# Input rows read features first, the mean moved into the down weights, the deviation onto the scores, and more buffers in the expert stage

## The diff under test

The host also hands over `x_t`, each group's rows with features first, and one array `W_up` that holds the transposed W_uk, W_uq and W_uv side by side. The kernel loads `x_t` straight into the layout in which the rows were turned before, unnormalised, and splits it. The mean of W_dq over its 512 input features is taken out of W_dq once, by a matmul with a matrix of 1/512 and a subtraction. The reciprocal deviation of each token multiplies its scores in the operation that adds the mask. The token-first rows are still loaded, for their statistics alone. In the prologue loads and folds stand in another order, with the output folds between the others. In the expert stage rows, indices and results have two buffers per place; the gather of a pair starts one pair earlier, the wait for the earlier scatter moves from VectorE's scaling to GpSimd's next scatter, and the loops take two pairs per turn.

```diff
-            sp.dma_start(cst[:, :], consts)...
-            sp.dma_start(xin[:, :, :], x[0:GB]...)...
-            sp.dma_start(ctxT0[:, :, :], ctx[0]...)...
-            sp.dma_start(wkvc_r[:, :, :], W_kvc...)...
-            load_down()
+            sp.dma_start(wkvc_r[:, :, :], W_kvc...)...
+            sp.dma_start(ctxT0[:, :, :], ctx[0]...)...
+            load_down()
+            sp.dma_start(xT, x_t[0].rearrange("(c p) t -> p c t", p=P)).then_inc(xt_in, 16)
+            sp.dma_start(cst[:, :], consts)...
             load_small()
             load_up(0)
             load_rope()
+            load_out(0)
+            sp.dma_start(xin[:, :, :], x[0:GB]...)...
             for i in range(1, NQ):
                 load_up(i)
-            for i in range(NQ):
                 load_out(i)
...
             def load_context(u, r, k):
-                wait_filled(sp, u, "x1", r)
+                sp.wait_ge(x_split, k + 1)
...
+            def rows_turned(g):
+                k, n = U_BODY.earlier("lg", g)
+                hold(sp, filled[k], n)
+                sp.wait_ge(x_split, g + 1)
+                load_turned(g + 1)
...
             # TensorE
-            def rows(u, r, gn, name):
-                pe.wait_ge(ln1_done, gn + 1)
-                turn_in(u, r, name, xn)
-            def queries(u, r):
-                for name in ("x0", "x1"):
-                    wait_drained(pe, u, name, r)
+            def queries(u, r, gn):
+                pe.wait_ge(x_split, gn + 1)
...
+            for c in range(DC):
+                ins = pe.matmul(o[:, 0:2 * P], share[:, :], wdq_r[:, c, :], start=(c == 0), stop=(c == DC - 1))
...
             # ScalarE
-            def rows(u, r, name):
-                i = int(name[1])
-                hi(u, name, r, flat(aT_hi[:, 2 * i:2 * i + 2, :]))
+            def rows(gn, g):
+                if g is not None:
+                    act.wait_ge(score_ready, g * (GB * NQ) + (NQ + 1))
+                act.wait_ge(xt_in, gn * 16 + 16)
+                act.activation(flat(aT_hi[:, :, :]), flat(xT), ACT.Copy).then_inc(hi_done, 1)
...
             # VectorE
-            def norm_in(gn):
-                dve.wait_ge(rstd1_ready, gn + 1)
-                for s in range(GB):
-                    ins = dve.tensor_scalar(xn[:, s, :], xin[:, s, :], mv1[:, s, 0:1], rstd1[:, s:s + 1],
-                                            ALU.subtract, ALU.mult)
-                ins.then_inc(ln1_done, 1)
...
-                dve.tensor_tensor(probs[:, hs, :], S_BANK[c]..., outside[s]..., ALU.add).then_inc(masked, 1)
+                dve.wait_ge(rstd1_ready, g + 1)
+                dve.scalar_tensor_tensor(out=probs[:, hs, :], in0=S_BANK[c]...,
+                                         scalar=rstd1[:, bass.ds(g * GB + s, 1)],
+                                         in1=outside[s]...,
+                                         op0=ALU.mult, op1=ALU.add).then_inc(masked, 1)
...
-            def turned(hs, u, r, name):
-                i = int(name[1])
-                lo(hs, u, name, r, flat(aT_lo[:, 2 * i:2 * i + 2, :]), flat(aT_hi[:, 2 * i:2 * i + 2, :]))
+            def rows_low(hs, r):
+                dve.wait_ge(hi_done, hs.done("x", r))
+                dve.tensor_tensor(flat(aT_lo[:, :, :]), flat(xT), flat(aT_hi[:, :, :]).bitcast(F32), ALU.subtract)\
+                    .then_inc(x_split, 1)
...
+            o = wait_filled(dve, u, "wm", 0)
+            dve.tensor_tensor(wdq_r[:, :, :], wdq_r[:, :, :], o[:, 0:2 * P].unsqueeze(1).to_broadcast([P, DC, 2 * P]),
+                              ALU.subtract).then_inc(wdq_centred, 1)
...
             # expert stage: VectorE's scaling
-                    dve.wait_ge(y_added[s], n * 16)
-                    dve.tensor_scalar(ysb[s][:, :], Y_BANK[s][:, :], ...)
+                    wait(dve, y_added[s], n * 16 - 16)
+                    dve.tensor_scalar(ysb[s][k][:, :], Y_BANK[s][:, :], ...)
...
             # expert stage: GpSimd
-            def gather_next(i):
+            def gather_next(i, k):
                 for s in range(2):
-                    pick(i * 2 + (4 + s), s, i * 16 + 32)
+                    pick(i * 2 + (4 + s), s, k, i + 1)
                 for s in range(2):
-                    pool.wait_ge(xt_full[s], i + 2)
-                    fetch(s, i * 2 + (s + 5))
+                    fetch(s, k, i * 16 + 32, i * 2 + 6)
...
                     pool.wait_ge(ids_ready[s], n)
                     pool.wait_ge(y_done[s], n)
+                    pool.wait_ge(y_added[s], n * 16)
                     hold(pool, y_added[1 - s], other)
```

More of the change, by code:

```diff
@@ L53 @@
 PAIRS = TILES // 2
+assert PAIRS % 2 == 0
 WI = 2 * DC * 2 * M
@@ L133 @@
 OWN_KINDS = ("pt", "pv", "xt", "lg", "rk")
[L135 to L140, removed]
+PRO_NAMES = """kv wm qc kvc wa0 wa1 qr00 qr01 wa2 wa3 krt wb0 qt00 qr10 wb1 qt01 qr11 wb2 qt10 wb3 wa4
+    qt11 wa5 wa6 wa7 wb4 qa0 wb5 qa1 wb6 wb7 wa8 wa9 wa10 wa11 wb8 qa2 wb9 qa3 wb10 qa4 wb11 qa5 wa12 wa13
+    wa14 wa15 wb12 qa6 wb13 qa7 wb14 wb15""".split()
+PRO_SPLITS = """wkvc ctx x wdq kv qc kvc wqr0 wqr1 wa0 wa1 wa2 wa3 krt wb0 qt00 wb1 qt01 wb2 qt10 wb3 wa4
+    qt11 wa5 wa6 wa7 wb4 qa0 wb5 qa1 wb6 wb7 wa8 wa9 wa10 wa11 wb8 qa2 wb9 qa3 wb10 qa4 wb11 qa5 wa12 wa13
+    wa14 wa15 wb12 qa6 wb13 qa7 wb14 wb15""".split()
 LAST_NAMES = [n for n in BODY_NAMES if n[:2] in OWN_KINDS]
@@ L333, in xattn_moe_program @@
                       .rearrange("p (e t) -> p e t", e=E) for i in range(2))
-        xg = [sb(f"xg{s}", [P, D], F32) for s in range(2)]
+        xg = [[sb(f"xg{s}{k}", [P, D], F32) for k in range(2)] for s in range(2)]
         xgT_hi = [sb(f"xgT_hi{s}", [P, DC, P], F32R) for s in range(2)]
@@ L358, in xattn_moe_program @@
         ctx_split = sem("ctx_split")
+        xt_in = sem("xt_in")
+        x_split = sem("x_split")
+        share_ready = sem("share_ready")
+        wdq_centred = sem("wdq_centred")
         w_up = [sem(f"w_up{i}") for i in range(NQ)]
-        w_uv = [sem(f"w_uv{i}") for i in range(NQ)]
         w_o = [sem(f"w_o{i}") for i in range(4)]
@@ L697, in absorbed, with absorbed_first @@
                 fill(u, f"qa{i}", ins)
+            def absorbed_first(i):
+                for h in (2 * i, 2 * i + 1):
+                    wait_drained(pe, U_PRO, f"wa{h}", 0)
+                absorbed(U_PRO, 0, i)
             def latents(u, r, gn, t_hi=aT_hi, t_lo=aT_lo):
@@ L834, in group @@
                 if more:
-                    queries(u, r)
+                    queries(u, r, g + 1)
                 sums(u, r, 0, 3)
@@ L885, in _ @@
             u = U_PRO
+            latents(u, 0, 0, cT_hi, cT_lo)
+            pe.wait_ge(share_ready, 1)
+            pe.wait_ge(w_dq, 16)
+            o = wait_free(pe, u, "wm", 0)
+            for c in range(DC):
+                ins = pe.matmul(o[:, 0:2 * P], share[:, :], wdq_r[:, c, :], start=(c == 0), stop=(c == DC - 1))
+            fill(u, "wm", ins)
+            wait_drained(pe, u, "wm", 0)
+            queries(u, 0, 0)
             pe.wait_ge(w_cst, 16)
[L887 to L890, removed]
             pe.wait_ge(w_small, 16 * N_SMALL)
@@ L901, in _ @@
             keys_turn(u, 0, 0)
-            fold_up(4)
+            fold_out(0)
             rotary_turn(u, 0, 0, 0, 0)
             rotary(u, 0, 1, 0)
-            fold_up(5)
+            fold_out(1)
             rotary_turn(u, 0, 0, 0, 1)
             rotary(u, 0, 1, 1)
-            fold_up(6)
+            fold_out(2)
             rotary_turn(u, 0, 0, 1, 0)
-            fold_up(7)
-            fold_up(8)
+            fold_out(3)
+            fold_up(4)
             rotary_turn(u, 0, 0, 1, 1)
[L913 to L924, removed]
+            for h in (5, 6, 7):
+                fold_up(h)
+            fold_out(4)
+            absorbed_first(0)
+            fold_out(5)
+            absorbed_first(1)
+            fold_out(6)
+            fold_out(7)
+            for h in (8, 9, 10, 11):
+                fold_up(h)
+            for i in (2, 3, 4, 5):
+                fold_out(i + 6)
+                absorbed_first(i)
+            for h in (12, 13, 14, 15):
+                fold_up(h)
+            for i in (6, 7):
+                fold_out(i + 6)
+                absorbed_first(i)
+            fold_out(14)
+            fold_out(15)
             pe.wait_ge(consts_ready, 3)
@@ L975, in turn_inner, with pair @@
                 ins.then_inc(it_full[s], 1)
-            def pair(i, wait_weights, first=False):
+            def pair(i, k, wait_weights, first=False):
                 up(i, wait_weights)
                 for s in range(2):
-                    turn_tokens(s, i + 2)
+                    turn_tokens(s, i + 2, 1 - k)
                 if not first:
@@ L987, in _ @@
             pe.wait_ge(map_ready, 1)
[L988 to L994, removed]
+            turn_tokens(0, 1, 0)
+            turn_tokens(1, 1, 0)
+            for i in range(E - EARLY + 1):
+                pair(i, i % 2, True, first=(i == 0))
```

(178 more changed lines are left out.)

88 lines of the change are left out of this document (36 added, 52 removed).

## What the kernel has to compute

```python
# attention: 16 heads of 128, 64 rotary features; q = layernorm(x)
kv_c = kv @ W_kvc                       # 512 -> 128
q_c  = q @ W_dq                         # 512 -> 192
q_nope, q_rope = q_c @ W_uq, rope(q_c @ W_qr)
k_nope, v, k_rope = kv_c @ W_uk, kv_c @ W_uv, rope(kv_c @ W_kr)
scores = (q_nope . k_nope + q_rope . k_rope) / sqrt(192)
scores = where(seg_id - 8 <= key <= seg_id, scores, -1e30)
x = x + (softmax(scores) @ v) @ W_o
# experts: 8, the best 2 of each token
xn = layernorm(x)
top_logits, top_idx = top_k(xn @ w_gate, 2)
x = x + sum over the 2 experts of softmax(top_logits) * ((silu(xn @ wi_0) * (xn @ wi_1)) @ wo)
# layernorm(x) = (x - mean) / sqrt(var + 1e-5), with no weight and no bias
```

## Where the time went without the edit

| | us |
|---|---|
| median of 3 runs | 1681.38 |
| lowest, highest | 1678.9, 1681.71 |
| profiled execution, its own time | 1690.58 |
| its span in the trace | 1688.8 |
| TensorE matmul busy | 1569.4 (93%) |
| TensorE weight load busy | 1369.7 (81%) |
| VectorE busy | 1169.5 (69%) |
| ScalarE busy | 752.9 (45%) |
| GpSimd busy | 488.8 (29%) |

### Its profile

How to read it: one execution, slowest core, us unless ns; L and a number is a source line. 1 busy time by engine, 2 the same in 40 slices (tenths; PEclk the granted TensorE clock), 3 DMA queues, 4 the chain that set the end, 5 groups by cost and what they waited for, 6 DMA issues and landing times. The chain is left out here.

```text
span 1688.8 us, 32505 instructions
## 1 busy us (share of the span) xinstructions
PE 1569.4 (93%) x9720; PEld 1369.7 (81%) x9721; DVE 1169.5 (69%) x2464; ACT 752.9 (45%) x2017; POOL 488.8 (29%) x655
## 2 busy tenths in 40 slices
PE   5999999999999999999999999999966999999993
PEld 4789898888989898898989888898945777778772
DVE  5767777776867777776767777686765655566652
ACT  3545353534435353544535353543524544444441
POOL 2112111221212112221211122121113555566653
PEclk9999999999999999999999999999987999999996
DMA  9010111001011100001011101100308555565654
GB/s 314 7 44 27 44 36 37 30 32 37 25 43 44 37 25 37 31 31 43 25 44 37 37 28 35 37 25 31 94 25 270 108 98 98 93 111 101 105 99 68
DMA packets 67237, 105.32 MB, mean 62 GB/s; under 512 B 8208, under 2 KB 32016, under 8 KB 67216
## 3 DMA queue, kind: packets, MB, share of 16 engines
q0 software_dynamic: 18928, 39.66, 13.1%
q1 hardware_dynamic: 48288, 65.40, 11.5%
HBM read 68.53 MB, written 36.50 MB: 62 GB/s over the span
## 5 line engine op out<-in xcount | busy, mean ns | idle before, releaser
L1019 ACT ACTIVATE probs<-probs,negmax 128x128 f32<-128x128 f32 x512 | 198.8, 391 | 95.2 <-DVE negmax L1282 95.2
L1003 ACT ACTIVATE tT_hi<-bank 128x512 fp32r<-128x512 f32 x256 | 150.7, 595 | 200.9 <-PE bank L758 159.0
L1809 POOL TENSOR_TENSOR rotc<-rotc,rots 128x256 f32<-128x256 f32 x64 | 47.4, 740 | 591.1 <-DVE rots L1326 591.1
L613 PE MATMUL bank<-Bo_hi,tT_hi 128*128 128x512 f32 x512 | 204.4, 399 | 0.2 <-DVE tT_lo L1239 0.2
L1239 DVE TENSOR_TENSOR tT_lo<-bank,tT_hi 128x512 fp32r<-128x512 f32 x256 | 174.6, 687 | 42.6 <-ACT tT_hi L1003 40.9
L615 PE MATMUL bank<-Bo_hi,tT_lo 128*128 128x512 f32 x512 | 202.0, 395 | 0.0
L614 PE MATMUL bank<-Bo_lo,tT_hi 128*128 128x512 f32 x512 | 201.8, 394 | 0.0
L1003 ACT ACTIVATE q_abs<-bank 128x512 fp32r<-128x512 f32 x160 | 95.7, 598 | 171.5 <-PE bank L695 119.5
L1904 POOL DMA_INDIRECT rows_out<-ysb,ids x72 | 130.5, 1812 | 84.7 <-issue 56.6
L1738 DVE TENSOR_SCALAR ysb<-bank,listed 128x512 f32<-128x512 f32 x72 | 54.0, 751 | 142.7 <-DMA rows_out<-ysb,ids 141.7
L614 PE MATMUL bank<-kvT_lo,q_abs 128*128 128x128 f32 x512 | 141.1, 276 | 0.0
(11 more groups left out here) (243 smaller groups left out, 4480.2 us busy)
## 6 DMA issues: line engine op xcount, KB each, us to landing
xin<-x SPq DMA_DIRECT2D x16, 512.0 KB, 4.3
x<-x SPq DMA_DIRECT2D x32, 256.0 KB, 2.7
rows_out<-x SPq DMA_DIRECT2D x32, 256.0 KB, 2.0
xn_rows<-xn SPq DMA_DIRECT2D x32, 256.0 KB, 2.0
wi<-L_ffn_wi SPq DMA_DIRECT2D x16, 512.0 KB, 4.6
xn<-ctx SPq DMA_DIRECT2D x15, 512.0 KB, 3.5
wo_r<-L_xattn_W_o SPq DMA_DIRECT2D x4, 1024.0 KB, 10.3
wos<-L_ffn_wo SPq DMA_DIRECT2D x8, 512.0 KB, 4.7
```

What stands on the lines that cost most here:

```text
L613: pe.matmul(o, l_hi, r_hi, start=start, stop=False, skip_group_check=True)
L1003: act.activation(dst, o[:, n0:n1], ACT.Copy).then_inc(hi_done, 1)
L1019: ins = act.activation(probs[:, h, :], probs[:, h, :], ACT.Exp, bias=negmax[:, h:h + 1], accum_out=rowsum[:, h:h + 1])
L1809: pool.tensor_tensor(c_[:, :, 0:h], c_[:, :, 0:h], s_[:, :, h:R], ALU.subtract).then_inc(rot_done, 1)
```

## Forecast, written ahead of the run

The prediction took TensorE to bound the kernel nearly everywhere and summed savings of 12.9 (loop), 3 (prologue) and 10 us (expert stage) to 26 us, giving 1655 us, with 1641 to 1668 us in 8 of 10 cases.

## Measured

Change in run time: -0.87%.

| | before | after |
|---|---|---|
| median of 9 runs, us | 1681.71 | 1665.6 |
| lowest, highest, us | 1678.9, 1686.27 | 1661.07, 1677.98 |
| ratio after to before, 95% interval | | 0.9913 (0.989 to 0.9936) |
| profiled execution: own time, span, us | 1690.58, 1688.8 | 1669.09, 1667.1 |

The changed kernel is 14.6 us faster by the ratio (0.0087 x 1681.71). The two profiled spans lie 21.7 us apart, since the profiled execution of before stands 8.9 us above its median and that of after 3.5 us above its own; so the spans say where time went, and the ratio says how much.

A forecast was written before the change was run, and what follows sets the result against it.

The forecast's parts named there:

- The loop, counted at 12.9 us: In the loop, TensorE loses eight transposes of input rows per group, 0.86 us, saving 12.9 us over 15 groups.
- VectorE's work in the loop, counted as no longer than before: In the loop, VectorE drops two normalisations per group, gains one subtraction, and scaling rides on the mask addition; nothing counted.
- The rival in which that operation reads PSUM at half the speed: In 16 groups, the fused mask addition surfaces about 3 us each: 48 us, about 1703 us; slower by over 0.2%: 0.05.
- The prologue, counted at 3 us less: In the prologue, context latents need only two loads and their split, while queries wait for centred weights; 3 us saved.
- The expert stage, counted at 10 us of waits gone: In the expert stage, two row buffers start gathers a pair earlier, two result buffers uncouple VectorE from scatters; 10 us saved.
- The end, counted at nothing as the last scatters were to stay: At the end of the expert stage, the transition and the last scatters stay, with no saving counted.

## Afterwards

### Why the prediction was right on the time and wrong on three of its steps

1665.6 us lies in the range of 1641 to 1668 us around 1655 us, and faster was the right side. Of the 26 us that were counted, 14.6 us came. That they were enough for the range is in part luck: between the two traces the prologue came out 6.4 us worse than counted, and the end, from the last turn of gathered rows on, counted at nothing, 5.1 us better.

**The main cause** of the gain is twofold. TensorE bounds the loop, and eight turns per group were taken off it: a group went from 75.09 to 74.38 us, which is 10.7 us in 15 groups; the longer prologue takes 3.4 us of that back, and with the attention part of the change alone the kernel was 7.1 us faster. And in the expert stage VectorE no longer waits for the scatter of the results: with one result buffer put back, and the two row buffers and the loops of two pairs kept, the kernel took 1680.14 us and its ratio to the kernel before was 0.9976, 4.0 us less, where the whole change has 0.9913, 14.6 us less. From 1285 to 1640 us VectorE's waits for scatters went from 125.6 us to 14.5 us by the change, and to 108.0 us with the one buffer put back.

**The loop, counted at 12.9 us: right in kind, a little too large.** The two places where the turns stood shrank by 0.86 us, just as counted; 0.15 us per group came back in small waits behind them, and 15 groups gave 10.7 us.

**VectorE's work in the loop, counted as no longer than before: held.** The mask addition with its scalar takes 748 ns instead of 689 ns, 0.5 us per group, and TensorE's waits for VectorE in 14 groups are 18.1 us instead of 18.0. The rival in which that operation reads PSUM at half the speed and makes the kernel slower is excluded by these times.

**The prologue, counted at 3 us less: wrong.** It took 3.4 us more. The prediction looked at its start, where TensorE's first matmul did move from 14.33 to 7.73 us, and gave the new order of the folds (the products of the up weights with each other) no price. That order puts the last four up folds right ahead of the query products that need them, and VectorE's 3.5 us of constants, statistics and masks between them. TensorE waited 3.47 us there, and the granted clock was 0.66 from 65 to 70 us behind it. With the constants and masks moved to an earlier idle time of VectorE and the statistics between two folds the loop started at 68.90 us instead of 73.32 us, 1.0 us earlier than before the change: a third of the 3 us counted. Executions differ here by more than that: the loop started at 72.8 to 75.8 us in the five traces with the new prologue as it is, and at 69.9 and 71.6 us in the two with the old one.

**The expert stage, counted at 10 us of waits gone: right in size, wrong in reason.** Two row buffers were to let each gather start a pair earlier and so end the waits for rows. They stayed, 9.2 us for 10.7 us, and with one row buffer they were 7.1 us. What fell were TensorE's waits put down to issue, from 5.4 us to none, and the one for split down weights, from 5.6 to 3.3 us; together with the rows they went from 21.7 to 12.5 us, near the 10 us counted. The pairs became 9.6 us shorter between the two traces. A gather with a free buffer still stands in GpSimd's queue behind scatters, one of which waits over 4 us for another. With the gathers issued ahead of those scatters, the same buffers gave 1656.28 us and no wait for rows after 1300 us. But with one row buffer and the old order of the gathers the kernel took 1657.57 us, which is not told apart from that, and its ratio to the kernel before, 0.9843 (0.982 to 0.9865), lies clear below that of the whole change, 0.9913 (0.989 to 0.9936). So the second row buffer brought nothing that the times show, in either order, and the change is faster without it. Why is not settled. In the trace of the change TensorE's granted clock fell to 0.51 and 0.52 for 7 us at the end of each of the two longest waits for rows, of 3.0 us; with the gathers ahead neither these waits nor the low clock stand there. The Trainium skill, "DMA: Bandwidth & Descriptors", section "SWDGE vs HWDGE vs iDMA", says that a DMA which accumulates can be issued from GpSimd only; no run here tried another engine, and what the runs changed was the order on GpSimd. What did give the time was the second result buffer, which the prediction named in passing and gave no price of its own. The expert stage of the change put alone into the kernel before gave 11.4 us. VectorE's wait of 125.6 us for the scatters stood in the trace of before, on an engine that is busy 69% of the span; busy and waiting together filled the pair.

**The end, counted at nothing as the last scatters were to stay: wrong, in the good direction.** From the last turn of gathered rows to the end it took 36.5 us before and 31.4 us after. With one result buffer put back it took 34.9 us, with the expert stage alone 34.2 us; no run was made to explain it.

**What is left.** The attention part alone gave 7.1 us, the expert stage alone 11.4 us; the sum of 18.5 us is at the edge of the interval of the whole, 10.8 to 18.5 us. TensorE's clock may account for the rest: in two of the eight profiled executions, one of each kernel here, the first group ran at 0.50 for 15 to 20 us, at a cost of 7.9 and 9.5 us against the first group of the changed kernel, and among the nine runs of the change the three longest (1674.67 to 1677.98 us) had the lowest mean clock, 0.968 to 0.971. That these had such a group would fit, but is not shown, as only one of the nine has a trace.

### What to carry to other kernels

An engine that is busy two thirds of the time can still set the pace: add its waits to its busy time within one turn of the loop, and if the sum is the turn, a second buffer behind it can be worth more than one in front, as it was here. A second buffer in front brought nothing while the transfer that fills it was issued behind something that waits, so read the issuing queue's order first. When work is reordered, look for what now stands between a producer and its consumer, not at how early the first instruction starts.

### What the runs showed of the hardware that was not expected

At the loop's start TensorE waits 1.88 to 1.92 us in all eight traces. In six of them full clock follows, as in the changed kernel with 1.00 in the windows from 70 to 95 us; in two of them half clock follows, with TensorE busy all the time: 0.51, 0.50 and 0.50 from 70 to 85 us in the kernel with VectorE's constants and masks moved forward, and a first group of 80.5 us with one result buffer put back. Only the two levels of 1.2 and 2.4 GHz appear, as 0.50 and 1.00; windows between them mix the two. The Trainium skill, "TensorE: Matmul & The Clock Gate", section "Part 1: The HAM clock gate", says of the gate's setting that "K is binary", so that only two occur; the trace agrees with 0.50 and 1.00. What decides between them at this place was not found out: the first matmuls behind the wait ran at full speed in both cases (0.28 us for a 256-column product), and the clock fell only then.
